# A graph layer on one core: order of the first loads, order of two VectorE steps, and the split of bias and closing work

## The diff under test

- Weights are loaded right after `dst`, ahead of `src`, and the bias for GpSimd is loaded last. ScalarE waits for `dst` and the weights before it issues the clearing transfer, which is now in two parts (6 rows and 5 rows of 1,024 columns, before 10 in one), the second one after the hats. GpSimd makes the zeros and clears `w_bd`. A Sqrt runs first on ScalarE. The first piece of maps is 8 groups and no longer 32.
- VectorE does `place(s - 2)` ahead of `scale_root`.
- GpSimd adds the biases of chunks below 27 that are not multiples of three (18 chunks; before, the 24 odd ones of all 49); TensorE adds the other 31. GpSimd closes the chunks from 36 on (13; before 7), in its stream of gathers, three groups behind the closing step.

```diff
+BIASES_END = 27
+CLOSES_FROM = 36
+CLOSE_LAG = 3
-        MAP_PIECES = ((0, 32), (32, 96), (96, GRP))
+        MAP_PIECES = ((0, 8), (8, 48), (48, GRP))
...
                 load_rows(dst_r[:].rearrange("g q p -> g (q p)"), dst, dst_in)
+                for q in range(4):
+                    sp.dma_start(w_c[q * C:(q + 1) * C, :, :], weight.rearrange("k i o -> i k o")).then_inc(weights_in, 16)
                 sp.wait_ge(rows_padded, 3)
                 load_rows(src_r[:], src, idx_rows_in)
                 sp.dma_start(bias_r[:], root_b.rearrange("(a c) -> a c", a=1).broadcast_to([3, C])).then_inc(bias_in, 16)
-                sp.dma_start(bias[:], root_b.rearrange("(a c) -> a c", a=1).broadcast_to([P, C])).then_inc(bias_all_in, 16)
-                for q in range(4):
-                    sp.dma_start(w_c[q * C:(q + 1) * C, :, :], weight.rearrange("k i o -> i k o")).then_inc(weights_in, 16)
...
+                sp.dma_start(bias[:], root_b.rearrange("(a c) -> a c", a=1).broadcast_to([P, C])).then_inc(bias_all_in, 16)
                 sp.wait_ge(sweeps_made, 1)
-                sp.wait_ge(idx_made, 1)
-                sp.wait_ge(weights_placed, 4)
+                sp.wait_ge(tables_up, 3)
...
-                act.wait_ge(zeros_made, 1)
-                act.dma_start(agg[:, 0:DMA_END].rearrange("p (n z) -> p n z", n=ZERO_ROWS),
-                              zeros[:].unsqueeze(1).broadcast_to([P, ZERO_ROWS, ZERO_ROW])).then_inc(agg_zero_in, 16)
+                def clear_rows(n0, n1):
+                    act.dma_start(agg[:, n0 * ZERO_ROW:n1 * ZERO_ROW].rearrange("p (n z) -> p n z", n=n1 - n0),
+                                  zeros[:].unsqueeze(1).broadcast_to([P, n1 - n0, ZERO_ROW])).then_inc(agg_zero_in, 16)
                 act.wait_ge(consts_made, 1)
+                nc.scalar.activation(rooted[:], zero[:], ACT.Sqrt)
...
                 clear(0)
+                act.wait_ge(dst_in, 3 * 16)
+                act.wait_ge(weights_in, 4 * 16)
+                act.wait_ge(zeros_made, 1)
+                clear_rows(0, 6)
                 act.wait_ge(attr_clipped, 1)
...
                         last.then_inc(hats_made, 1)
+                clear_rows(6, ZERO_ROWS)
                 clear(1)
...
+                nc.gpsimd.memset(zeros[:], 0.0).then_inc(zeros_made, 1)
+                nc.gpsimd.memset(w_bd[:], 0.0).then_inc(w_bd_zero, 1)
                 pool.wait_ge(idx_in, 16)
...
-                nc.vector.memset(zeros[:], 0.0).then_inc(zeros_made, 1)
-                nc.vector.memset(w_bd[:], 0.0).then_inc(consts_made, 1)
...
             def on_pool(c):
-                return c % 2 == 1
+                return c < BIASES_END and c % 3 != 0
...
-            POOL_CLOSES = [c for c in range(NCH) if closes[c] >= GRP - 2]
+            POOL_CLOSES = list(range(CLOSES_FROM, NCH))
+            def pool_closes_after(g):
+                return [c for c in POOL_CLOSES if min(closes[c] + CLOSE_LAG, GRP - 1) == g]
...
                             for c in pool_biases_after(g):
                                 add_bias(c)
-                        for c in POOL_CLOSES:
-                            close_nodes(c)
+                            for c in pool_closes_after(g):
+                                close_nodes(c)
...
                             if s in close:
                                 invert_degree(close[s])
+                            if near:
+                                place(s - 2)
                             if s in summing:
                                 scale_root(summing[s])
-                            if near:
-                                place(s - 2)
```

More of the change, by code:

```diff
@@ L145, in build_gnn @@
         zeros_made = sem("zeros_made")
+        w_bd_zero = sem("w_bd_zero")
         agg_zero = sem("agg_zero")
@@ L153, in build_gnn @@
         early_in = [sem(f"early_in{g}") for g in range(EARLY)]
-        CONSTS = 6 + 8 + 2 + 1
+        CONSTS = 5 + 8 + 2 + 1
         TABLE_STEPS = 7
@@ L176, in build_gnn @@
             maps_r = tmp("maps_r", [GRP, GT, MAPS, P])
-            ZERO_ROW, ZERO_ROWS = 1024, 10
+            ZERO_ROW, ZERO_ROWS = 1024, 11
             zeros = tmp("zeros", [P, ZERO_ROW])
@@ L210, in build_gnn @@
             again = tmp("again", [1, 1])
+            rooted = tmp("rooted", [P, 1])
             sweeps_f = tmp("sweeps_f", [1, 1])
             DMA_END = ZERO_ROW * ZERO_ROWS
-            ACT_CUTS = (DMA_END, DMA_END + 3000, DMA_END + 6800, DMA_END + 14200)
-            DVE_CUTS = (DMA_END + 14200, AGG_COLS)
+            ACT_CUTS = (DMA_END, DMA_END + 2600, DMA_END + 5800, DMA_END + 13200)
+            DVE_CUTS = (DMA_END + 13200, AGG_COLS)
             def turned(table):
@@ L283, in make_hats @@
                         last.then_inc(hats_made, 1)
+                clear_rows(6, ZERO_ROWS)
                 clear(1)
                 act.wait_ge(weights_done, 2)
-                act.wait_ge(consts_made, 6)
+                act.wait_ge(w_bd_zero, 1)
                 for q in range(4):
@@ L544, in on_pool, with on_pool_until @@
             def on_pool(c):
-                return c % 2 == 1
+                return c < BIASES_END and c % 3 != 0
+            def on_pool_until(c):
+                return sum(on_pool(i) for i in range(c + 1))
             def pool_biases_after(g):
@@ L590, in close_nodes @@
                             pool.wait_ge(T["mean"], c + 1)
-                            pool.wait_ge(T["pool_biased"], (c + 1) // 2)
+                            pool.wait_ge(T["pool_biased"], on_pool_until(c))
                             nc.gpsimd.tensor_tensor(node[c % RING][:], node[c % RING][:], means[c % 2][:], ALU.add
@@ L627, in load_nodes @@
                                     sp.wait_ge(maps_out[n], 16)
-                                sp.wait_ge(agg_zero_in, 16)
+                                sp.wait_ge(agg_zero_in, 2 * 16)
                             sp.dma_start(node_view(c), blocks_view(x, c)).then_inc(x_in[slot], 16)
@@ L721, in add_window @@
                             if g == 0 and t == 0:
-                                dve.wait_ge(agg_zero_in, 16)
+                                dve.wait_ge(agg_zero_in, 2 * 16)
                                 dve.wait_ge(agg_zero, 4)
@@ L749, in add_root @@
                             if not on_pool(c):
-                                dve.wait_ge(T["biased"], c // 2 + 1)
+                                dve.wait_ge(T["biased"], c + 1 - on_pool_until(c))
                             nc.vector.tensor_tensor(node[c % RING][:], node[c % RING][:], ps_root, ALU.add
@@ L777, in mean_message @@
                             dve.wait_ge(T["summed"], c + 1)
-                            dve.wait_ge(T["pool_biased"], (c + 1) // 2)
+                            if on_pool_until(c):
+                                dve.wait_ge(T["pool_biased"], on_pool_until(c))
                             nc.vector.scalar_tensor_tensor(
```

## The program it belongs to

```python
h = jnp.maximum(_layernorm(x, axis=-1), 0.0)
basis = _basis(pseudo)                     # edges x 9, from two numbers an edge
messages = jnp.einsum('ek,ei,kio->eo', basis, h[src], weight)
out = jnp.zeros(...).at[dst].add(messages)
degree = jnp.zeros(...).at[dst].add(1)
out = out / jnp.maximum(degree, 1.0)[:, None]
out = out + h @ root_w.T + root_b
return x + out
```

## Where the time went without the edit

| what | before |
| --- | --- |
| time, median of 3 | 598.97 us |
| profiled execution: time, span | 600.35 us, 598.7 us |
| busy: TensorE, VectorE, ScalarE, GpSimd | 521.6, 483.7, 360.2, 412.1 us |
| first turn of the loop, VectorE L676, starts | 36.11 us |
| clearing of `agg` by DMA | 5120.0 KB, 24.1 us to landing |
| busy share of the DMA engines, 0 to 30 us | 0.91 |
| VectorE waits: for the bias product L1024 at L751, for the weights at L396 | 25.1 us (17 times), 9.9 us (once) |
| GpSimd waits for a turn of the loop (L676), to issue gathers | 17.9 us (17 times) |
| gathers issued, groups turned by 200 us | 155 (of 38.75 groups), 34 |

### Profiler output for the unedited kernel

One profiled execution on the slowest core, in us unless ns is written; L12 is line 12 of the kernel. 1 busy time (PEld: TensorE's weight loads), 2 busy tenths in 40 slices (PEclk: granted clock), 3 DMA queues, 4 the chain that ended last, 5 costly groups with the idle time before them and its releaser, 6 DMA issues. The chain is left out here.

```text
span 598.7 us, 14549 instructions
## 1 busy us (share of the span) xinstructions
PE 521.6 (87%) x4114; PEld 454.0 (76%) x4114; DVE 483.7 (81%) x1356; ACT 360.2 (60%) x1104; POOL 412.1 (69%) x429
## 2 busy tenths in 40 slices
PE   0229999999999999999999999998899989999870
PEld 0118998999899888988888887887777777887760
DVE  8355766687778878888888998988898989999974
ACT  6276676777666667666666666555555555555520
POOL 6777677777777777777777777777777666650042
PEclk9999999999999999999999999999999999999985
DMA  8979776689687978887789799788968677977343
GB/s 237 286 143 187 159 148 144 134 166 166 125 162 159 161 151 159 175 162 161 153 153 177 148 177 156 145 162 159 168 129 175 139 153 149 163 144 144 64 64 57
DMA packets 237157, 92.24 MB, mean 154 GB/s; under 512 B 216590, under 2 KB 222864, under 8 KB 236980
## 3 DMA queue, kind: packets, MB, share of 16 engines
q1 hardware_dynamic: 222338, 79.20, 66.8%
q0 software_dynamic: 12544, 6.45, 7.8%
q10 hardware_dynamic: 2196, 5.66, 3.2%
HBM read 71.60 MB, written 14.41 MB: 144 GB/s over the span
## 5 line engine op out<-in xcount | busy, mean ns | idle before, releaser
L159 POOL DMA_INDIRECT xg<-in_x_dram,src_idx x368 | 348.2, 946 | 122.8 <-issue 104.9
L965 PE MATMUL bank<-w_bd,spread 128*128 128x128 f32 x1764 | 219.8, 279 | 21.0 <-DVE placed L707 20.6
L965 PEld LDWEIGHTS bank<-w_bd,spread 128*128 128x128 f32 x1764 | 205.5, 192 | 30.5 <-DVE placed L707 30.1
L729 DVE TENSOR_TENSOR agg<-agg,bank 128x99 f32 (+4 forms) x392 | 114.2, 291 | 47.4 <-DVE agg L729 13.2
L695 DVE SCALAR_TENSOR_TENSOR spread<-bank,maps 128x1024 f32<-128x1024 f32 x98 | 119.5, 1219 | 18.6 <-ACT spread L866 10.8
L977 PE MATMUL bank<-placed,onehot 128*128 128x198 f32 (+4 forms) x784 | 124.6, 300 | 3.1 <-DVE agg L729 2.2
L889 ACT ACTIVATE onehot<-iota_row,minus_plane 128x128 f32<-128x128 f32 x392 | 126.4, 409 | 0.0
L977 PEld LDWEIGHTS bank<-placed,onehot 128*128 128x128 f32 x784 | 107.1, 192 | 6.3 <-DVE agg L729 3.2
L861 ACT ACTIVATE sq<-bank 128x128 f32<-128x128 f32 x98 | 27.2, 277 | 103.5 <-PE bank L947 103.5
L707 DVE TENSOR_TENSOR placed<-scaled,bank 128x384 f32<-128x384 f32 (+4 forms) x98 | 65.7, 671 | 1.0 <-PE bank L965 0.9
L894 ACT ACTIVATE onehot<-onehot 128x512 f32<-128x512 f32 x98 | 61.6, 629 | 0.0
(11 more groups left out here) (119 smaller groups left out, 565.9 us busy)
## 6 DMA issues: line engine op xcount, KB each, us to landing
maps<-basis_maps SPq DMA_DIRECT2D x392, 128.0 KB
node<-in_x_dram SPq DMA_DIRECT2D x48, 256.0 KB, 5.6
out_dram<-node SPq DMA_DIRECT2D x48, 256.0 KB, 3.5
xg<-in_x_dram,src_idx POOLq DMA_INDIRECT x368
agg<-zeros ACTq DMA_DIRECT2D x1, 5120.0 KB, 24.1
basis_maps<-maps_r SPq DMA_DIRECT2D x1, 1024.0 KB, 14.9
basis_maps<-maps_r SPq DMA_DIRECT2D x1, 512.0 KB, 14.1
attr_r<-in_edge_attr_dram ACTq DMA_DIRECT2D x1, 384.0 KB
```

Source lines behind the costliest of these rows:

```text
L159: return nc.gpsimd.indirect_dma_start(out=rows, out_offset=None, in_=x, in_offset=bass.IndirectOffsetOnAxis(idx, 0)).then_inc(landed, 16)
L729: nc.vector.tensor_tensor(a, a, ps_win[t][:, 0:win * CW], ALU.add).then_inc(S["win_added"], 1)
L965: last = nc.tensor.matmul(ps_msg[:, 0:GT * C], spread[g % 2][:, n, :], w_bd[:, k, :], start=(n == 0), stop=(n == K - 1))
```

## Expected

Bounds: VectorE's 9.87 us wait for weights before the first step, then TensorE, with VectorE nearly one late. Sum: 598.97 - 7 (start) - 3 (placing) - 3 (closes) + 2 (bias products) = 588 us, range 581 to 595.

## Measured

Change in run time: -0.55%.

The changed kernel took 596.02 us (median of 5 runs, 594.63 to 596.22) against 598.97 us before: the ratio is 0.9945, with a 95% interval of 0.993 to 0.9959. That is 3 us faster, where 11 us were forecast, and just above the forecast range of 581 to 595 us. The profiled execution spans 594.2 us (before 598.7 us).

What follows compares the result with a forecast made beforehand.

Steps and rivals of the forecast that it cites:

- the 9.87 us that VectorE waited for the weights: Start, before the first step: with the weights ahead of the clearing, this 9.87 us wait should go.
- ScalarE's held hats: Start: ScalarE holds its hats back until the weights have landed, which takes back some 3 us.
- in a nearly full DMA window: Start: the clearing ends later, close to the first add to the table; takes some gain back, no size given.
- the gain booked for the start: Start, net: minus 7 us, which stays because early TensorE is full; one or two 1.28 us table loads also leave.
- I had 4: Steps: minus 3 for the placing, minus 3 for chunks closed by GpSimd, plus 2 for added bias products.
- Placing ahead of the root's scaling: Steps: removes TensorE's waits for VectorE's placing (20.6 us in all) where TensorE is the bound; minus 3 us.
- The bias split: Steps: six more bias products on TensorE, some 0.3 us each; plus 2 us.
- Six more chunks closed by GpSimd: Steps, chunks 36 to 41: each saves VectorE about an add of 512 columns, 0.68 us; minus 3 us.
- GpSimd's gathers: Steps: five more early biases (6 us) and a start 7 us sooner shrink the some 20 us lead without exhausting it.
- the rival named as strongest: First 60 steps: gathers' lead exhausted, GpSimd paces, early gain lost, added products remain; about 601 us; slower given 0.04.

## Review

### Why the prediction was wrong

**The wait for the weights went, and the start still got longer.** The prediction took the 9.87 us that VectorE waited for the weights as time to be gained, set against it some 3 us for ScalarE's held hats (the functions that the basis maps are made of) and a late clearing, and booked minus 7 us. The hats were no loss: ScalarE began them at 9.25 us in place of 8.84 us. The wait did go, and the loop's first turn came at 26.79 us in place of 36.11 us. But the first spread, VectorE's product of the first group's rows with its basis maps, came at 45.30 us in place of 39.74 us: plus 5.6 us. The failed step is the reading of that wait as a cause. Behind it the DMA engines were moving the clearing and the maps written to DRAM, and the loop's first loads stand behind these whether or not the weights are waited for: before, they were done by the time the loop began (DMA share 0.27 from 30 to 35 us, and the maps were waited for 3.32 us); after, the wait for the maps was 18.21 us. The prediction said "in a nearly full DMA window", and gave that no term of its own.

**The main cause of the small gain is that the clearing transfer was held back until the destinations and the weights had landed.** It left the DMA engines part idle (129 GB/s from 5 to 10 us, before 315 GB/s) in a start that has much to move. With the hold alone taken out, and the clearing so issued at 3.76 us in place of 8.51 us, the first spread started at 37.94 us and the kernel took 589.13 us, a ratio of 0.9828 to the kernel before and not 0.9945: the hold cost 7.0 us. Up to 0.9 us of that can be the hats, which it held back as well (9.25 us, without it 8.52 us). The idle time from 5 to 10 us is less than half of it: by 25 us the run without the hold was 1.9 MB ahead, 0.8 MB of them from that stretch, the rest moved at a higher rate while the engines were about as busy, and why isn't known. The hold bought nothing: the weights landed a median of 4.5 us after issue either way (before 13.7 us), and what had freed them was their place in the program, ahead of the clearing (2.52 us, before 4.72 us) and of the source loads. The Trainium skill (DMA: Bandwidth & Descriptors, Issuing engines are not separate DMA queues) says that transfers of all issuing engines end up on the same 16 DMA engines and interleave. The runs agree: with the later pieces of the written maps moved from SyncE's to ScalarE's queue the first spread came only 2.6 us earlier and the kernel took 594.37 us, while with 2,560 KB of the clearing done by ScalarE itself it came 10.9 us earlier and the kernel took 587.39 us.

**Of the gain booked for the start next to nothing came even so.** With the clearing not held back the first spread stands at 37.94 us; with the old start and the same loop it stands at 38.17 us, and that kernel took 590.24 us. So all the other changes of the start together are worth about nothing: VectorE then waits 11.72 us for maps in place of 8.4 us for weights and 3.32 us for maps. What the weights' place brings by itself wasn't run. Two things in the same change may have eaten it. The clearing by DMA grew by 512 KB, by my estimate some 2 us (2,560 KB fewer gave 10.9 us). And the maps are written in pieces of 8, 40 and 50 rows in place of 32, 64 and 2: the packet records show at most 10 of their packets in flight at once, before 13, and the DMA engines' busy share was 0.78, 0.83 and 0.51 from 30 to 45 us while VectorE waited for the maps. That rival, an uneven load of the engines, is open. What is shown to move the start is when the clearing is issued and how many bytes it has.

**The steps gained 10.1 us, and I had 4.** The small net hides two misses of opposite sign: the start came out 12.6 us worse than booked, the steps 6.1 us better, and that the forecast was missed by 8 us only is luck. So it would have been without the hold: 589.13 us lies next to the 588 us forecast, with a start that gained at most 2 us in place of 7 and steps that gained some 10 us in place of 4. With all the loop's changes and the old start the kernel took 590.24 us, ratio 0.9859. By term:

- Placing ahead of the root's scaling: minus 3 forecast. Alone it gave 596.89 us, ratio 0.9964, minus 2.2 us. The size was right, and so was the reason. TensorE's waits for the placing fell by 11.8 us, but the time by a fifth of that. Part of the rest came back as another wait: its wait for VectorE's add to the table (L977) grew from 2.2 to 7.4 us.
- The bias split: plus 2 forecast, as the six added products on TensorE, and about minus 6 measured (with all the loop's changes group 49's spread comes 6.1 us earlier after the first one than with the placing alone, long before any added close). The term had the wrong sign: it counted the total of products and not where they stand. TensorE is full in the first steps (50.00 of 50 us busy from 50 to 100 us before), and there the products became fewer (of chunks 0 to 26 nine, before 14). A product costs more than its own 0.38 us: VectorE's wait for the bias product in the sum of a chunk, up to 2.4 us for one, fell from 25.1 us before (20.1 us with the placing alone) to 14.6 us with the loop's changes. The added products stand late, and there such waits stayed small (after 310 us they sum to 1.6 us, with the placing alone to 1.3 us). That this is the way the 6 us came about is argued from these waits; how they divide between the products' own time and the waits isn't measured.
- Six more chunks closed by GpSimd: minus 3 forecast; 1.9 us are gained in the stretch where they fall, by the difference of two kernels.
- GpSimd's gathers: forecast that their lead shrinks and lasts. It lasted. VectorE has no wait for a gather before or after, and one of under 1 us (0.7 and 0.9 us) in two of the other runs.

So the rival named as strongest, a start gained and then lost to GpSimd's pace, did not happen. What came true was a loss in the start's DMA, and no rival named it.

### What to carry to other kernels

Before a wait for a transfer is booked as a gain, look at what else the DMA engines move behind it and at the next load after it: if they are near full until then, the wait moves to the next load, and what helped here was fewer bytes or an earlier start of them. Don't idle the DMA engines in such a stretch to let a small load pass, when putting it first in its queue does the same. Look too at how a transfer is cut when its pieces are changed in passing: here that went in with the rest and can't be told apart any more. Price work moved between engines by the stretch it moves out of and into; the totals (six products more) gave the wrong sign here.

### What the runs showed of the hardware

- At the same DMA share (1.02 and 1.00 against 1.03 and 1.03) the engines moved 288 and 297 GB/s from 10 to 20 us in the kernel after and 366 and 387 GB/s with the clearing issued earlier. The share says that the engines are occupied, not how much they move. What mixture of transfers makes the difference stays open.
- SyncE's four issues of 128 KB of maps took 7.56 us beside the traffic of the start, and 1.70 us in the kernel with the old start. The issues themselves slow down, and what stands behind them in the program goes out later: in the kernel after the first load of nodes was issued at 34.50 us, 7.6 us after the maps of group 0 (before 36.72 us, 1.7 us after them), and TensorE waited 17.9 us for it (before 2.1 us).
- A transfer in ScalarE's stream placed after an activation was handed out before that activation ran (issued at 19.73 us, the copy placed ahead of it ran from 21.53 us).
- Of the 98 written rows of maps, 16 KB a packet, up to 13, 15 and 16 were in flight at once in the three kernels that cut them as 32, 64 and 2 rows, and at most 10 to 12 in the five that cut them as 8, 40 and 50. The last one ended at 32.3 to 33.1 us in the three and at 38.1 us in the kernel after.
